# A fused attention and mixture-of-experts layer: exponentials three pairs of heads behind the maxima instead of four

**Profiler page.** The page is one execution under the profiler, slowest core; times in us unless marked ns, Lnnn a source line. Parts: engine busy times, 40 slices in busy tenths (PEclk is TensorE's granted clock), DMA queues, the critical chain, the costliest instruction groups (busy, mean ns, idle before and its releaser), DMA issues. The chain is left out here.

```text
span 775.8 us, 15353 instructions
## 1 busy us (share of the span) xinstructions
PE 611.3 (79%) x4062; PEld 367.3 (47%) x4062; DVE 534.1 (69%) x2184; ACT 385.6 (50%) x816; POOL 350.0 (45%) x538
## 2 busy tenths in 40 slices
PE   2588899899999997999999994852588777777840
PEld 1233444446545544545546452431477655666630
DVE  1477667678889987889989992477277565655530
ACT  2225675576775684676685773521133333333310
POOL 3504343252352351352352431200587888888870
PEclk9967999899999999899999997875599999999985
DMA  3445517228228138128136117530289888855547
GB/s 112 117 129 155 139 47 199 57 89 211 92 84 219 64 108 198 64 84 218 65 114 162 63 37 210 173 126 34 83 201 212 184 186 186 187 93 92 97 66 226
DMA packets 74813, 100.52 MB, mean 130 GB/s; under 512 B 8800, under 2 KB 69216, under 8 KB 71520
## 3 DMA queue, kind: packets, MB, share of 16 engines
q1 hardware_dynamic: 61488, 77.36, 35.1%
q0 software_dynamic: 12288, 18.88, 14.1%
q10 hardware_dynamic: 944, 3.21, 1.3%
HBM read 68.22 MB, written 35.00 MB: 133 GB/s over the span
## 5 line engine op out<-in xcount | busy, mean ns | idle before, releaser
L855 DVE CUSTOM_DVE_ANT_0 junk<-ps_max,causal 128x512 bf16<-128x512 f32 (+3 forms) x512 | 225.8, 484 | 42.6 <-PE ps_max L680 41.3
L449 POOL TENSOR_SCALAR_AFFINE_SELECT pT<-pT 128x256 f32<-128x256 f32 (+1 forms) x320 | 116.4, 372 | 236.2 <-ACT pT L567 233.7
L567 ACT ACTIVATE pT<-ps_exp 128x512 f32<-128x512 f32 x320 | 179.8, 593 | 81.7 <-PE ps_exp L696 80.8
L680 PE MATMUL ps_max<-Ks,Qs 96*128 96x512 bf16 (+3 forms) x512 | 128.5, 316 | 16.6 <-DMA Qs<-parts_d 8.2
L696 PE MATMUL ps_exp<-Qs,Ks 99*128 99x512 bf16 (+3 forms) x512 | 125.3, 308 | 8.3 <-DMA Qs<-npT 7.1
L989 POOL DMA_INDIRECT acc_d<-ys,dst_idx x64 | 101.5, 1586 | 26.3 <-issue 18.4
L711 PE MATMUL ps_pv<-pT,Va 128*32 128x512 f32 (+3 forms) x1024 | 98.4, 456 | 2.6 <-ACT oT L501 2.6
L680 PEld LDWEIGHTS ps_max<-Ks,Qs 96*128 96x128 bf16 x512 | 44.0, 100 | 117.1 <-DVE rowmax L855 50.3
L979 POOL DMA_INDIRECT xe<-table_d,src_idx x64 | 63.3, 989 | 21.0 <-issue 15.2
L1150 PE MATMUL ps_h<-xeT,expert_weights 128*96 128x128 f32 x512 | 71.1, 284 | 0.0
L1033 DVE SCALAR_TENSOR_TENSOR gated<-th,ps_h 96x128 f32<-96x128 f32 x64 | 18.1, 283 | 72.5 <-ACT th L1081 72.5
(11 more groups left out here) (114 smaller groups left out, 976.0 us busy)
## 6 DMA issues: line engine op xcount, KB each, us to landing
parts_d<-part SPq DMA_DIRECT2D x96, 128.0 KB
Ks<-parts_d SPq DMA_DIRECT2D x16, 384.0 KB, 4.3
Qs<-parts_d SPq DMA_DIRECT2D x16, 384.0 KB, 5.3
expert_weights<-in_L_ffn_gate_proj_dram SPq DMA_DIRECT2D x64, 96.0 KB, 2.7
expert_weights<-in_L_ffn_up_proj_dram SPq DMA_DIRECT2D x64, 96.0 KB, 2.8
expert_weights<-in_L_ffn_down_proj_dram SPq DMA_DIRECT2D x64, 96.0 KB, 3.2
table_d<-row SPq DMA_DIRECT2D x8, 640.0 KB, 3.1
xa<-in_L_attn_x_dram SPq DMA_DIRECT2D x8, 512.0 KB, 6.7
```

The lines of the kernel that those rows point to most:

```text
L449: pool.affine_select(out=diag, in_=diag, compare_op=ALU.is_ge, fill=0.0, base=0, pattern=[[0, blocks], [1, P]], channel_multiplier=-1)\
L567: act.activation(dst, src, ACT.Exp, scale=SCALE).then_inc(s_exp, 1)
L680: mm = pe.matmul(ps_max[n % MBANKS][:, at:at + w], Qs[par][0:KROWS, h, P * qb:P * qb + P], Ks[par][0:KROWS, h, 0:w], start=True, stop=True)
L855: dve.tensor_tensor_reduce(junk[:, o:o + w], ps_max[n % MBANKS][:, at:at + w], causal[:, T - w:T], 1.0, 0.0, ALU.add, ALU.max, rowmax[:, q ...
```

**Old kernel.**

- time, median of 3 runs: 772.94 us (772.51 to 775.43)
- profiled execution: 777.54 us, span 775.8 us
- PE / PEld busy: 611.3 us (79%) / 367.3 us (47%)
- DVE / ACT / POOL busy: 534.1 us (69%) / 385.6 us (50%) / 350.0 us (45%)
- 230 to 305 us: PE / DVE / ACT / POOL busy: 71.41 / 69.87 / 52.12 / 26.68 us of 75
- 455 to 530 us: PE / DVE / ACT / POOL busy: 49.22 / 41.08 / 30.72 / 12.71 us of 75
- last attention step on DVE (L844): starts at 542.74 us, 0.22 us

**Task.**

```python
x = x + attn(layernorm(x))        # x: (8, 512, 256) f32, 16 heads of 16, causal softmax
x = x + moe(layernorm(x))         # 64 experts, top 8 of softmax(x @ router), capacity 128
# attn:
q, k, v = split(x @ w_attn)
att = softmax(where(causal, q @ k.T * 0.25, -inf))
y = (att @ v) @ w_proj
# moe, for each expert: gather its tokens, silu(xe @ gate) * (xe @ up) @ down,
# times the routing weight, added to the token's row
```

**Modification.**

`LAG` goes from 4 to 3: at pairs 0 to 2 of a turn the exponentials are those of pairs 5 to 7 of the batch before, at pairs 3 to 7 those of pairs 0 to 4 of the turn's own batch. The values' places go with it, from pair 5 on instead of pair 6. The four steps of each negated maximum stand together, the transposes `npT` stand earlier, and other steps are moved in the tables; with the order of `JOBS` the PSUM buffer of some jobs changes too. The program of SyncE is not edited.

```diff
-LAG = PAIRS // 2
+LAG = 3
...
         JOBS = [
-            (0, 0, "yT", 0, -2), (0, 1, "yT", 1, -2), (0, 3, "proj", 0, -2), (0, 4, "npT", 3, -1),
-            (1, 4, "proj", 1, -2), (1, 4, "xnT", 0, 1), (2, 2, "xnT", 1, 1), (2, 3, "npT", 0, 0),
+            (0, 0, "yT", 0, -2), (0, 1, "npT", 3, -1), (0, 2, "yT", 1, -2), (0, 3, "proj", 0, -2),
+            (1, 4, "proj", 1, -2), (1, 4, "xnT", 0, 1), (2, 1, "npT", 0, 0), (2, 2, "xnT", 1, 1),
             (2, 4, "qk", 0, 1), (3, 1, "qk", 1, 1), (3, 1, "qk", 2, 1), (3, 4, "qk", 3, 1),
-            (5, 0, "npT", 1, 0), (5, 1, "x2T", 0, -2), (5, 4, "x2T", 1, -2), (5, 4, "o", 0, -1),
-            (6, 3, "lg", 0, -2), (6, 4, "o", 1, -1), (7, 0, "npT", 2, 0), (7, 1, "v", 0, 1),
-            (7, 1, "o", 2, -1), (7, 1, "o", 3, -1), (7, 4, "ch", 0, -2), (7, 4, "v", 1, 1),
+            (4, 1, "npT", 1, 0), (5, 0, "o", 0, -1), (5, 1, "x2T", 0, -2), (5, 3, "o", 1, -1),
+            (5, 4, "x2T", 1, -2), (6, 1, "npT", 2, 0), (6, 3, "lg", 0, -2), (6, 3, "o", 2, -1),
+            (6, 4, "o", 3, -1), (7, 1, "v", 0, 1), (7, 4, "ch", 0, -2), (7, 4, "v", 1, 1),
         ]
...
         DVE_AT = {
-            (0, 0): [("neg0", 3, -1), ("neg1", 3, -1), ("neg2", 3, -1)],
+            (0, 0): [("neg0", 3, -1), ("neg1", 3, -1), ("neg2", 3, -1), ("neg3", 3, -1)],
...
-            (4, 0): [("neg1", 1, 0)], (4, 2): [("neg2", 1, 0)], (4, 3): [("neg3", 1, 0)],
-            (5, 1): [("find", 2, -3)], (5, 3): [("find", 3, -3)], (5, 4): [("find", 4, -3), ("neg0", 2, 0)],
-            (6, 0): [("find", 5, -3), ("neg1", 2, 0)], (6, 1): [("neg2", 2, 0)],
-            (6, 2): [("o", 0, -1), ("neg3", 2, 0)], (6, 3): [("top8", 0, -2), ("o", 1, -1)],
-            (6, 4): [("cut", 0, -2)], (7, 1): [("o", 2, -1), ("choose", 0, -2), ("o", 3, -1)],
+            (4, 0): [("neg1", 1, 0), ("neg2", 1, 0), ("neg3", 1, 0)],
+            (5, 1): [("find", 2, -3)], (5, 2): [("o", 0, -1)], (5, 3): [("find", 3, -3)], (5, 4): [("find", 4, -3), ("neg0", 2, 0)],
+            (6, 0): [("neg1", 2, 0), ("neg2", 2, 0), ("neg3", 2, 0), ("o", 1, -1)], (6, 1): [("find", 5, -3)],
+            (6, 3): [("top8", 0, -2)],
+            (6, 4): [("o", 2, -1), ("o", 3, -1), ("cut", 0, -2)], (7, 1): [("choose", 0, -2)],
...
             if p < LAG:
-                return (i - 1, (rep - 1) % 2, 2 * (p + LAG)) if there(rep, -1) else None
+                return (i - 1, (rep - 1) % 2, 2 * (p + PAIRS - LAG)) if there(rep, -1) else None
             return (i, rep % 2, 2 * (p - LAG)) if there(rep, 0) else None
...
-                            off = 0 if p >= 6 else -1
+                            off, v = (0, p - LAG - 2) if p >= LAG + 2 else (-1, p - LAG - 2 + PAIRS)
                             if there(rep, off):
-                                g = (p + 2) // 2 % NG
-                                value_part(i + off, (rep + off) % 2, g, p % 2, f // 2)
+                                value_part(i + off, (rep + off) % 2, v // 2, v % 2, f // 2)
```

**Outcome.** Change in run time: +10.7%.

The changed kernel took 857.88 us (854.92 to 860.85) against 772.73 us (768.80 to 775.43) before: 1.1067 times as long, 95% interval 1.1022 to 1.1112. The profiled execution has a span of 856.2 us where the one before had 775.8.

The account below looks back on a forecast made before the run. The prediction took SyncE's in-order queue, carrying negated maxima to the exponentials' rows, as what decides beside TensorE and VectorE. Sum: 772.9 + 31 us for seven batches' stalls - 9 us at the end = 795 us, between 779 and 809.

Parts of the forecast that it names:

- the rows of group 1 leave SyncE's queue only behind twelve stores: Attention stage, pair 5: rows leave after 401.31 us, the exponential needs them at 398.46; TensorE stands about 6 us.
- the 31 us forecast: Loss in the attention turns: seven batches have the next batch's stores, at 4.5 us lost each, 31 us.
- moving the transpose forward does not help: Transpose of group 1's negated maxima: its earlier place gains nothing, as the rows still leave after 401.31 us.
- of 6 us only 4.5 are lost: Stop at group 1's exponential: VectorE has some queued maxima to drain, so 4.5 us of TensorE's 6 count as lost.
- group 2's rows have time enough after the first stop: SyncE's queue: group 2's rows sit behind the stack loads, but the first stall already gives them time; no loss added.
- 9 us less at the end: End: group 2's transpose about 5 us earlier, some 4 us less between the second projection's two additions; together about 9 us.

**Why the prediction missed: slower as forecast, but one stop of several was counted.**

The main cause of the 85 us is that TensorE, which takes its matmuls in program order, is stopped between four and five times in every turn, on average, on the way from a group's maxima to its exponentials. On this way the maxima of four heads are negated on VectorE, transposed on TensorE, copied by ScalarE and carried by SyncE's queue into the rows that the exponentials read. In the eight turns the stops at these transposes and exponentials come to 61.1 us where they were 10.4. That is 50.7 of the 58.8 us by which TensorE's idle time grew (84.4 against 25.6 us). The other part of the loss is 25.2 us more busy time (421.6 against 396.4) for the same work at a lower granted clock; idle and busy time together make up the 83.7 us by which the turns grew, within the rounding of the windows.

Experiments tie this to both parts of the change. With the lag and the places of the attention output put back, and the new places of negations and transposes kept, the kernel took 816.0 us, 42 us above the one before; the shorter lag, with the attention output's places that go with it, brings the other half.

- **Forecast: the rows of group 1 leave SyncE's queue only behind twelve stores, and the exponential one pair earlier must wait about 6 us.** The mechanism is right. With transposes that read constants, and so wait for nothing on VectorE's negations, the stop at that exponential was 4.63 us in one turn, and 31.7 us in the seven turns with stores, near the 31 us forecast. In the changed kernel it was 3.12 us in the same turn, with 2.87 us of standing already spent at the transpose ahead of it: 6.0 us in all.
- **Forecast: moving the transpose forward does not help, and was counted as free.** This is the first step that failed. The transpose stands one fill (a fifth of a pair) behind its negations. TensorE can lead VectorE by three fills, one for each PSUM buffer of maxima; at each such transpose it gives the lead up and stands until VectorE has caught up. The waits at the transposes rose from 3.3 to 41.4 us, of which 14.3 stand for group 2's transpose waiting for a PSUM buffer that VectorE empties, in a step of the attention output, later still. With the old lag the transposes' waits, 47.9 us there, went with a loss of 42 us.
- **Forecast: of 6 us only 4.5 are lost, as VectorE has maxima queued.** Wrong the other way. At the transpose the queued maxima were what TensorE waited for. In the stop at the exponential, in the turn read above, VectorE had maxima for another 1.1 us and then stood 4.05 us itself. The two pairs with these stops took 18.7 us instead of 9.9 in the next turn.
- **Forecast: group 2's rows have time enough after the first stop.** Right for the rows from turn 2 on (counted from 0), where no exponential waits for them; in turns 0 and 1 one waited 4.3 and 3.0 us. That the first stop gives the time fits the run with group 1's rows ahead of six of the stores: there the waits for group 2's rows in the turns rose from 7.3 to 42.3 us, and the kernel took 890.5 us; but the loads ahead of these rows slipped too, so that run does not show it alone. What was left out is the transpose ahead of these rows, which stood 2.25 us in turn 4.
- **Not in the sum: the clock.** TensorE was busy for 81.7 us of the turns with the granted clock at half, 1.2 instead of 2.4 GHz, where it was 29.9 us before (summed from the records of the clock and of the matmuls). Half of the 51.8 us is 25.9 us, about the growth of the busy time. Fifteen half-clock stretches begin in the turns where there were three, ten of them in pairs 4 and 5, where TensorE had just stood.
- **Forecast: 9 us less at the end.** Measured 3.6 (82.7 to 79.1 us from the last maximum to the experts). The expert loads did start 5 us earlier against the last maximum, and VectorE's wait for `xb`, the input of the residual addition, shrank from 13.4 to 8.4 us. The other 4 us did not come: the two additions of the projection stood 6.2 us apart, not 4.7. The second projection now stands behind the exponentials of group 3, at which TensorE waited 2.11 us for rows that leave behind `xb`.

Put together: 31 us forecast for the turns and 83.7 measured. I had looked at one link, found it too late by 6 us and taken the others as fitting. Easing one at a time shows that they did not fit: constants in the transposes 857.8 us, no gain; transposes two fills later 884.5 us, worse; the rows of both groups ahead in the queue 838.4 us; that and constants together 818.9 us. The remaining 48 us over the kernel before are seen in its trace as waits for `y`, the step that empties the attention output's PSUM buffers (20 us, 1 before), for rows (20 us, 7 before) and for maxima (10 us, 3 before) and as clock, but not taken apart by a run; which of these the new places of the attention output's steps bring stays open.

**What to carry to other kernels.**

Before you shorten the distance between two stages that several engines serve, each in the order of its program, write down the whole way (here last maximum, negation, transpose, copy, queue, rows, exponential) with the time at which each link is free, not only the link that looks worst; links in series cover one another, so taking one out can show no gain at all. A step of a leading engine that reads a following engine's newest result costs the lead, however short the step is: TensorE stood 2.9 us here for 0.4 us of transposes. And idle gaps of a few microseconds on TensorE may be paid twice, once as gap and once as slower matmuls behind it (58.8 and 25.2 us here).

**What the hardware showed that was not expected.**

The clock's price was 25 us beside 59 us of idle time. In six of the eight turns a half-clock stretch began within 1.1 us of the end of the stop of 2.6 to 2.9 us at group 1's transpose. The page "TensorE: Matmul & The Clock Gate" of the Trainium skill (Part 1) says that the throttled state is the default and that activity releases it; the trace agrees in that ten of the fifteen half-clock stretches begin in the two pairs with the stops, and the exponential's 512-column matmul takes 0.61 us there instead of 0.39.

Small transfers came late behind large ones. In the run with group 1's rows ahead of half of the stores, the 4 KB rows of group 2 were issued from 438.91 us on behind twelve stack loads of 128 to 384 KB, the last issue ending at 440.96, and the exponential could start at 446.84, 5.9 us later; the core's DMA engines were busy all the time from 439 to 447 us. In the kernel before, behind stores of 128 KB each, group 1's rows issued until 403.32 were in use at 404.55. "DMA: Bandwidth & Descriptors" of the Trainium skill (Queues, rings and completion order) says that each DMA engine takes a queue's descriptors in ring order, which fits.

A VectorE cast of 128x16 elements, 0.17 us as a rule, took 1.15 us twice in the changed kernel, one of them just in the negations that group 1's transpose waited for. GpSimd's subtraction had begun 0.03 us before it, and both ended at 325.5 to 325.6 us (timeline of turn 4):

```profile
324.39 1.15 POOL L465 TENSOR_TENSOR part<-rest,part 128x512 bf16<-128x512 f32 x1 [1.27 <-ACT part L522]
324.42 1.15 DVE L739 CAST nparts<-nrest 128x16 bf16<-128x16 f32 x1
```

The 32 casts of this kind in the changed kernel's trace fall into two kinds. Ten began while a GpSimd instruction had been running for 7 ns or more, and each of them ended 28 to 30 ns after that instruction, having taken 0.24 to 1.15 us. The other 22 took 0.16 to 0.18 us, among them seven during which a GpSimd instruction began, or that began within 1 ns of one. So the cast waited for the GpSimd instruction that had begun before it. The "GPSIMD Engine Reference" of the Trainium skill (Key points) says that GpSimd shares its SBUF interfaces with VectorE, and that it contends with VectorE instructions in a two-port mode or with two SBUF inputs; the cast has one input, and in which mode it ran no run here shows, so that the shared interface is the reason is argued, not tested.
